# A two-layer graph attention kernel on one core: operands of TensorE at new distances in SBUF, and one batch's loads in an earlier place

### Which function is being tuned?

```python
for l in range(L):                                   # B, S, H, L = 32, 256, 384, 2, all float32
    m_left = jnp.einsum('bsh,oh->bso', h, W_left[l])
    m_right = jnp.einsum('bsh,oh->bso', h, W_right[l])
    u_left = jnp.einsum('bih,bjh->bij', h, m_left) / temper       # temper = sqrt(H)
    u_right = jnp.einsum('bih,bjh->bij', h, m_right) / temper
    u = u_left * adj_tri + u_left * diag_mask + u_right * jnp.swapaxes(adj_tri, 1, 2)
    delta_exp_u = jnp.exp(u) * adj
    attention = delta_exp_u / (jnp.sum(delta_exp_u, axis=2, keepdims=True) + 1e-10)
    h_lin = jnp.einsum('bsh,oh->bso', h, W_lin[l]) + b_lin[l]
    ctx = jnp.matmul(attention, h_lin)
    h = jax.nn.relu(_layer_norm(ctx, ln_a[l], ln_b[l]))
x = _layernorm(x + h)
```

### What does the change do?

The operands of TensorE (`wr`, `wl`, `wt`, `ht`, `g`, `hl`, `pt`) are allocated by a new helper `placed`, all in a row. Each of them gets a start offset within a line of 64 words and a stride for every dimension, with unused words between. The three column blocks of a weight matrix, which lay 128 words apart, are 144 (`wr`) or 136 (`wl`) apart; the layers, the two halves of `ht` and the two sides get offsets of their own. The copies and splits that write the weights use views that follow this. The shapes of all matmuls stay the same. In the queue of loads, `fill_x` of the third batch moves from slot 0 to the place ahead of the second batch's adjacency and of layer 1's matrices; the rows of bias and of the norm (`load_rows`) move to slot 1, behind that slot's `fill_x` and `load_adj`.

```diff
     QUARTERS = P // TILE
+    LINE = 64
     DDOF = (H / (H - 1.0)) ** 0.5
...
-        def parts(name, shape):
-            return {"hi": sb(name + "_hi", shape, F32R), "lo": sb(name + "_lo", shape, F32R)}
-
         z_rows = nc.dram_tensor("z_rows", [STREAMS, S, H], F32).ap()
-        wr = parts("wr", [P, L, NH, H])
-        wl = parts("wl", [P, L, NH, H])
-        wt = parts("wt", [P, L, NH, H])
+        def placed(name, start, *dims):
+            def one(part):
+                size = dims[0][0] * dims[0][1]
+                view = sb(f"{name}_{part}", [P, -(-(start + size) // LINE) * LINE], F32R)[:, start:start + size]
+                for d, (count, _) in enumerate(dims):
+                    kept = "p " + " ".join(f"d{e}" for e in range(d))
+                    view = view.rearrange(f"{kept} (n r) -> {kept} n r", n=count)
+                    used = dims[d + 1][0] * dims[d + 1][1] if d + 1 < len(dims) else 1
+                    view = view[(slice(None),) * (d + 2) + (slice(0, used) if used > 1 else 0,)]
+                return view
+            return {"hi": one("hi"), "lo": one("lo")}
+        wr = placed("wr", 12, (L, 1344 + 53), (NH, 7 * LINE), (NH, P + 16), (P, 1))
+        wl = placed("wl", 40, (L, 1344 + 39), (NH, 7 * LINE), (NH, P + 8), (P, 1))
+        wt = placed("wt", 16, (L, NH * H + 32), (NH, H), (H, 1))
+        ht = placed("ht", 0, (HALVES, NH * S + 4), (NH, S), (S, 1))
+        g = placed("g", 48, (NH, 2 * S), (2 * S, 1))
+        hl = placed("hl", 16, (NS, 448), (HL, 1))
+        pt = placed("pt", 0, (NS, S), (S, 1))
         w_stage = sb("w_stage", [P, 3, NH, H])
...
         adj_t = sb("adj_t", [P, STREAMS, NS, S])
-        ht = parts("ht", [P, HALVES, NH, S])
-        hl = parts("hl", [P, NS, HL])
-        g = parts("g", [P, NH, 2 * S])
         zy = sb("zy", [P, STREAMS, NS, H])
         hl_full = sb("hl_full", [P, NS, H])
         masked = sb("masked", [P, NS, SCORES])
         expd = sb("expd", [P, NS, S])
-        pt = parts("pt", [P, NS, S])
...
+        def in_blocks(row):
+            return row.rearrange("p (c o) -> p c o", o=P)
         def load_tiles(dram, b, to, quarter):
...
                 sp.dma_start(b_row[:, 0, :], b_lin[0].partition_broadcast(P)).then_inc(bias_loaded, 16)
+                fill_x(start.shift(2))
                 load_adj(start.shift(1))
                 sp.wait_ge(wt_done, NH)
                 load_w(1, 2, w_lin)
                 for n, w in enumerate((w_right, w_left)):
                     sp.wait_ge(w_lo_ready, 2 * NH - 1 + n)
                     load_w(1, n, w)
+            def load_rows():
                 sp.dma_start(b_row[:, 1, :], b_lin[1].partition_broadcast(P)).then_inc(rows_loaded, 16)
...
                 if exists(after) and after.layer == 0:
-                    fill_x(after)
+                    if not is_first(s):
+                        fill_x(after)
                     load_adj(after)
+                if s.first_quad and s.phase == 1:
+                    load_rows()
                 if exists(after) and after.layer == 1:
...
                             pe.wait_ge(w_lo_ready, 2 * c + side + 1)
-                        last = nc.tensor.matmul(proj[c][:, at:at + S], w[a][:, s.layer, k, c * P:(c + 1) * P],
+                        last = nc.tensor.matmul(proj[c][:, at:at + S], w[a][:, s.layer, k, c, :],
                                                 ht[b][:, s.half, k, :],
...
                 for k in range(NH):
-                    nc.scalar.copy(w["hi"][:, l, k], w_stage[:, n, k]).then_inc(w_hi_ready, 1)
+                    nc.scalar.copy(w["hi"][:, l, k], in_blocks(w_stage[:, n, k])).then_inc(w_hi_ready, 1)
...
                 act.wait_ge(block_loaded[n][c], 16)
-                nc.scalar.copy((wr, wl)[n]["hi"][:, 0, :, at], w_stage[:, n, :, at]).then_inc(w_hi_ready, 1)
+                nc.scalar.copy((wr, wl)[n]["hi"][:, 0, :, c, :], w_stage[:, n, :, at]).then_inc(w_hi_ready, 1)
...
                     dve.wait_ge(w_hi_ready, (2 * l + n) * NH + k + 1)
-                    nc.vector.tensor_tensor(w["lo"][:, l, k], w_stage[:, n, k], w["hi"][:, l, k].bitcast(F32),
+                    nc.vector.tensor_tensor(w["lo"][:, l, k], in_blocks(w_stage[:, n, k]), w["hi"][:, l, k].bitcast(F32),
                                             ALU.subtract).then_inc(w_lo_ready, 1)
...
                 dve.wait_ge(w_hi_ready, 2 * c + n + 1)
-                nc.vector.tensor_tensor((wr, wl)[n]["lo"][:, 0, :, at], w_stage[:, n, :, at],
-                                        (wr, wl)[n]["hi"][:, 0, :, at].bitcast(F32),
+                nc.vector.tensor_tensor((wr, wl)[n]["lo"][:, 0, :, c, :], w_stage[:, n, :, at],
+                                        (wr, wl)[n]["hi"][:, 0, :, c, :].bitcast(F32),
                                         ALU.subtract).then_inc(w_lo_ready, 1)
```

### What did one profiled run look like?

The page is one execution under the profiler, slowest core; times in us unless marked ns, Lnnn a source line. Parts: engine busy times, 40 slices in busy tenths (PEclk is TensorE's granted clock), DMA queues, the critical chain, the costliest instruction groups (busy, mean ns, idle before and its releaser), DMA issues.

```text
span 975.7 us, 18762 instructions
## 1 busy us (share of the span) xinstructions
PE 959.2 (98%) x6589; PEld 957.2 (98%) x6589; DVE 766.3 (79%) x1689; ACT 523.2 (54%) x1089; POOL 382.7 (39%) x422
## 2 busy tenths in 40 slices
PE   9899999999999999999999999999999999999995
PEld 8899999999999999999999999999999999999995
DVE  5677898778887689777887688876888767986777
ACT  4355555455555465454554555544655555554554
POOL 2221564224542356313553235621455215552152
PEclk9999999999999999999999999999999999999998
DMA  9823245232452334513355224532245322562201
GB/s 213 174 73 69 53 109 136 66 71 45 121 129 49 71 71 104 131 38 71 71 112 128 53 52 97 118 95 66 39 104 141 78 58 50 100 155 64 41 18 48
DMA packets 305453, 84.85 MB, mean 87 GB/s; under 512 B 268240, under 2 KB 305360, under 8 KB 305360
## 3 DMA queue, kind: packets, MB, share of 16 engines
q1 hardware_dynamic: 304016, 82.87, 37.6%
q10 hardware_dynamic: 1344, 0.79, 0.3%
HBM read 58.46 MB, written 25.17 MB: 86 GB/s over the span
## 4 chain that ended last, share of the span: by engine, by line
PE 95%; SPq 3%; DVE 1%; issue 1%; DMA 0%; POOL 0%; POOLq 0%; ACT 0%; DVEq 0%
PE proj L410 41%; PE proj L421 20%; PE score L432 20%; PE ctx_ps L447 14%; SPq L284 1%; SPq L306 1%; DMA tiles<-in_x 0%; SPq L311 0%; DVE stats L779 0%; SPq L329 0%; DVE g_lo L727 0%; SPq L308 0%; SPq L345 0%; POOL out_inv L965 0%; DVE masked L742 0%
## 5 line engine op out<-in xcount | busy, mean ns | idle before, releaser
L546 ACT CAST g_hi<-proj 128x512 fp32r<-128x512 f32 x192 | 112.8, 588 | 180.0 <-PE proj L410 180.0
L970 POOL TENSOR_TENSOR hl_lo<-hl_full,hl_hi 128x384 fp32r<-128x384 f32 x126 | 142.0, 1139 | 98.8 <-ACT hl_hi L551 98.8
L410 PE MATMUL proj<-ht_hi,wr_hi 128*128 128x256 f32 x576 | 162.0, 282 | 0.0
L410 PE MATMUL proj<-ht_lo,wl_hi 128*128 128x256 f32 x576 | 161.4, 281 | 0.0
L410 PE MATMUL proj<-ht_hi,wr_lo 128*128 128x256 f32 x576 | 161.2, 281 | 0.0
L410 PE MATMUL proj<-ht_hi,wl_lo 128*128 128x256 f32 x576 | 161.2, 280 | 0.0
L410 PE MATMUL proj<-ht_lo,wr_hi 128*128 128x256 f32 x576 | 161.2, 280 | 0.0
L410 PE MATMUL proj<-ht_hi,wl_hi 128*128 128x256 f32 x576 | 161.1, 280 | 0.0
L727 DVE TENSOR_TENSOR g_lo<-proj,g_hi 128x512 fp32r<-128x512 f32 x192 | 129.7, 676 | 16.4 <-ACT g_hi L546 15.3
L432 PE MATMUL score<-g_hi,ht_hi 128*128 128x384 f32 x384 | 129.5, 337 | 2.9 <-DVE g_lo L727 2.9
L421 PE MATMUL proj<-wt_hi,ht_hi 128*128 128x384 f32 x384 | 131.0, 341 | 1.1 <-DVE g_lo L727 1.1
(11 more groups left out here) (107 smaller groups left out, 2324.0 us busy)
## 6 DMA issues: line engine op xcount, KB each, us to landing
x_res<-in_x SPq DMA_DIRECT2D x32, 384.0 KB, 3.7
z_rows<-zy SPq DMA_DIRECT2D x32, 384.0 KB, 2.4
tiles<-z_rows SPq DMA_DIRECT2D x128, 96.0 KB, 3.0
tiles<-in_x SPq DMA_DIRECT2D x124, 96.0 KB, 3.2
out<-zy SPq DMA_DIRECT2D x31, 384.0 KB, 2.7
adj_tiles<-in_adj SPq DMA_DIRECT2D x128, 64.0 KB, 2.6
adj_stage<-in_adj SPq DMA_DIRECT2D x32, 256.0 KB, 3.1
w_stage<-in_L_gnn_W_lin SPq DMA_DIRECT2D x2, 576.0 KB, 6.6
```

Of the source, the lines that this page charges most:

```text
L410: last = nc.tensor.matmul(proj[c][:, at:at + S], w[a][:, s.layer, k, c * P:(c + 1) * P], ht[b][:, s.half, k, :], start=(step == 0), stop=( ...
L546: nc.scalar.copy(g["hi"][:, c, :], proj[c][:, :]).then_inc(g_hi_ready, 1)
L970: nc.gpsimd.tensor_tensor(hl["lo"][:, i, 0:H], hl_full[:, i, :], hl["hi"][:, i, 0:H].bitcast(F32), ALU.subtract).then_inc(hl_lo_ready, 1)
```

### What were the times without the change?

| | |
|---|---|
| median of 3 | 979.47 us (976.91 to 979.61) |
| profiled execution, its own time | 977.4 us |
| its span | 975.7 us, mean granted clock 0.995 |
| PE busy | 959.2 us (98%), 6589 matmuls |
| DVE, ACT, POOL busy | 766.3 us (79%), 523.2 us (54%), 382.7 us (39%) |
| mean DMA rate | 87 GB/s |

### Did it help?

About level: a run takes 0.18% less time than it did.

| | before | after |
|---|---|---|
| median of 20 | 977.89 us (976.33 to 980.35) | 975.91 us (975.04 to 977.36) |
| ratio | | 0.9982, 95% interval 0.9976 to 0.9988 |
| span of the profiled execution | 975.7 us | 973.9 us |

What follows compares the result with a forecast made beforehand. The prediction took TensorE to set the end, with only its matmul spacing able to move the steady part. Its sum was 979.5 - 3.8 - 5.2 - 1 - 4 = 965.5 us, 80% range 952 to 977.

Steps and rivals of the forecast that it cites:

- The linear term, -3.8 us: Linear matmuls on TensorE: any offset gives the scores' spacing, saving 3.3 ns on each of 1152 matmuls, 3.8 us.
- Score and context, -1 us: Score and context matmuls on TensorE: already off the whole lines, they were given a gain of 1 us.
- Projection, -5.2 us: Projection matmuls on TensorE: 1.5 ns saved on average over the new distances, on 3456 matmuls, 5.2 us.
- The start, -4 us: Start of the kernel: third batch's tiles loaded early remove TensorE's idling and low clock, 4 us back.
- the short wait for layer 1's matrices: Start of the kernel: layer 1's matrices land later, and a short wait on them replaces the rest of the gain.
- The 1.6 us put on that stretch: Start of the kernel: 3.50 us on TensorE at a granted clock of 0.52 was taken to cost some 1.6 us.
- The other side: Whole kernel slower: projection 2 ns a matmul worse, 7 us, late matrices cancel the start's gain; about 983 us; slower 0.06.

### Why was the prediction wrong?

Main cause: the change is two changes that work against each other. With the new load order alone the kernel takes 971.6 us against 977.0 (ratio 0.9938); with the new placement alone it takes 980.9 (ratio 1.0035). The forecast counted the placement as a gain of 10 us, and it is a loss of 3.4 by that ratio. The 10 us did not come because the spacing of the matmuls gained next to nothing in sum, and the loss is a new wait of TensorE for VectorE once in eight slots.

**What bounds the kernel.** The forecast had TensorE at the end of nearly all chains, so that only the spacing of its matmuls could move the steady part. The first half holds. The second failed: the kernel before had no wait in the steady part, but ht_lo (through at 249.79 us) was only 0.41 us ahead of the matmul at which the program waits for it (250.20). At the end of every eighth slot, VectorE's instruction ht_lo (the low part of the next slot's input) and GpSimd's second hl_lo (the low part of linear's result) meet, at 248.85 us for instance. In the kernel before ht_lo took 0.94 us and GpSimd was held up, which cost nothing. At the new places GpSimd got through first in six of seven such meetings, ht_lo took 1.85 us, and the step to the next slot's first matmul grew from 0.18 to 0.79 us: six times 0.6 us, some 3.6 us. With GpSimd's instruction held behind ht_lo at the same places, 2.8 us came back (973.15 us).

The program waits for ht_lo ahead of a slot's first matmul, and the first matmul that reads it is the third, 0.23 us later; a wait put there would have spared up to that much each time, which was not tried. The Trainium skill, "SBUF — State Buffer", "Who interferes with whom", has a VectorE instruction with two SBUF inputs contend with a GpSimd instruction that reads SBUF, and whoever issues first blocks the other. The trace agrees on the contention: ht_lo reads h_t and ht_hi, and its 1.85 us are its own 0.95 and 0.9 more, beside a GpSimd instruction of 1.02 us. On the order it does not settle the rule: in the kernel before and in the kernel after, ht_lo is recorded as starting with GpSimd's instruction or up to 25 ns ahead of it, and yet GpSimd goes first in six cases.

**The linear term, -3.8 us.** Its reason had a false step: by the order of allocation it took wt and ht to be at whole lines, and in the compiled program they are 24 words apart within a line of 64. The kernel before never showed a distance of zero. The size was near all the same, because the neighbour it was compared with, scores at 173 ns, stood 16 words apart, and linear reaches the same 173.3 ns when it does: with that alone changed the kernel before goes to 974.3 us from 977.0. That the stated reason was false and the size still near is luck. The change put linear at 16 or 48 words in even slots (173.3 ns) and at 20 or 52 in odd ones (176), for 2.6 us.

**Score and context, -1 us.** The term had no reason beside it, and the step that these could only win failed. Scores stood at a good distance, 16 words, and came to 44 in odd slots (176 ns) and 48 in even ones: 173.1 ns to 175.0 on average, +2.2 us, and context 0.5 us more. That ate the linear gain. Distance does not explain all of it, as even slots of layer 0 take 174.9 ns and those of layer 1 173.5 with the same two buffers at the same places.

**Projection, -5.2 us.** The forecast scaled a hint from 384 columns down to 256 and took 1.5 ns. The means were 118.4 ns in both kernels. The two dozen places (column block, side, layer, half) gave 116.5 to 119.9 ns, some better and some worse than before; an average over many distances gave no gain. The kernel before had all its projection at 24 words, and its six groups still ran at 117.2 to 119.0 ns, so this distance alone does not set the spacing. This is the largest of the mis-sized terms.

**The start, -4 us.** The mechanism was right and the size too small: 5.7 us by the third slot, 5.5 in the time of the load order alone. TensorE's gaps (2.88 us and 0.9 us before) and the stretch at a granted clock of 0.52 went, and the short wait for layer 1's matrices that was to take some of it back did not come. The 1.6 us put on that stretch differ between executions: behind the same gap of 2.9 us the clock was low for about 3.4 us in the kernel before, for at least 6 us with wt alone moved, and not at all with the placement alone.

**The other side.** The forecast also had a picture of a slower kernel: some distances worse than before, projection 2 ns worse on average, late matrices, and a time near 983 us. It was right in sign for the placement, through scores. Projection 2 ns worse and late matrices did not occur. That two engines off the critical path might swap their order has no term in the forecast.

What stays open: which property of the new places tips the order of the two engines. Taking out the 4 words between the halves of ht removed the wait in the one execution that was profiled (968.75 us; the three others took 972.3 to 975.6); putting only hl back does not, and makes it ten waits in place of six. GpSimd's instruction starts 19 to 25 ns behind ht_lo in the kernel before and 0 to 25 ns behind it in the kernel after, and one quad of the same execution fell the other way, so the starts in the profile do not say which goes first. No run changed only that. It is also not shown why a bad distance costs TensorE time.

### What carries over to other kernels?

When a change touches every buffer, ask of each pair of instructions on VectorE and GpSimd that start at the same time which of them TensorE waits for, and fix that order by a semaphore or by moving one, before looking at nanoseconds of spacing. Read distances from the compiled addresses, not from the order of allocation, and change one pair at a time: here one pair moved alone gave 0.3%, and the whole set of them lost about as much. When the execution that was profiled is the fastest of its kernel, what it shows holds for that one.

### What did the hardware show?

The spacing of back-to-back matmuls at the full granted clock depends on where their operands lie in SBUF. The same 128x384 matmul took 176.8 ns at 24 words apart and 173.3 ns at 16 (4-byte words within a line of 64), and 175.7 to 176.0 at 20 or 52; scores took 173.1 to 173.3 ns at 16 and 175.8 to 176.1 at 44. Distances alike in this count are not all alike in time, though: at 48 words scores took 173.5 ns in layer 1 and 174.9 in layer 0, and projection at 24 took 118.6 ns in one kernel and 117.3 in the other, in the same column block. The Trainium skill, "TensorE: Matmul & The Clock Gate", "Step-by-step: what each phase is for", says that loading the next weights takes no SBUF read bandwidth from the running matmul. No run here times the weight load's read by itself, so the dependence on place neither bears this out nor speaks against it.

A VectorE instruction of 0.95 us (ht_lo) took 1.85 us beside a GpSimd one of 1.02 us, and GpSimd's took 1.66 us where VectorE's kept its 0.95. Which of the two is held up can change when only the places of buffers change: GpSimd went first in none of seven such meetings in the kernel before, in six of seven in the kernel after, and in seven of seven with the placement alone.
